# An eight-core attention kernel: where the turn of the softmax weights, the attended product and the output stand in nine pairs of heads

## The edit

In the steps of pairs 2 to 6 and 11 to 14 the turn of the last pair moves behind the scores. In pairs 3 to 6 and 12 to 14 the attended product of the pair two back follows it, and the output product of the pair three back stands behind the keys. Pairs 7 and 15 do two attended products and two outputs, so that the boundary of the two applications finds what it found before. The attended result of the pairs in LAGGED lies in one bank for both heads. ScalarE splits two parts of the next block before it takes the queries, and VectorE does the softmax before it takes the values.

```diff
+    LAGGED = 1, 2, 3, 4, 5, 10, 11, 12, 13
+
-    def attended(h):
+    def attended(s, h):
 
         at = h * TOK
-        return bank(core, (BANK_C, BANK_T)[h])[:, at:at + TOK]
+        return bank(core, BANK_T if h == 1 and s not in LAGGED else BANK_C)[:, at:at + TOK]
...
-    def turn_weights(pe, s):
+    def turn_weights(pe, s, attended_pairs=None):
         pe.wait_ge(weight_done, s + 1)
         if s > 0:
             pe.wait_ge(t_done, s)
-            pe.wait_ge(c_lo_done, HP * s)
+            pe.wait_ge(c_lo_done, HP * (s if attended_pairs is None else attended_pairs))
...
             elif s == 2:
                 queries(pe, s)
-                turn_weights(pe, s - 1)
                 values(pe, s)
                 scores(pe, s)
-                attend(pe, s - 1)
-                output(pe, s - 2)
+                turn_weights(pe, s - 1)
...
-            else:
+            elif s % PAIRS == PAIRS - 1:
                 keys(pe, s)
+                output(pe, s - 3)
                 queries(pe, s)
-                turn_weights(pe, s - 1)
+                turn_weights(pe, s - 1, s - 2)
+                attend(pe, s - 2)
                 values(pe, s)
                 scores(pe, s)
                 attend(pe, s - 1)
                 output(pe, s - 2)
+            else:
+                keys(pe, s)
+                if s != PAIRS + 3:
+                    output(pe, s - 3)
+                queries(pe, s)
+                values(pe, s)
+                scores(pe, s)
+                turn_weights(pe, s - 1, s - 2 if s != PAIRS + 3 else s - 1)
+                if s != PAIRS + 3:
+                    attend(pe, s - 2)
...
             split_high(core, act, s + 1, 0)
+            if s % PAIRS == PAIRS - 1:
+                take_queries(act, s)
+                take_weights(act, s - 1)
+                take_attended(act, s - 2)
+                split_high(core, act, s + 1, 1)
+                exponents(act, s)
+                take_attended(act, s - 1)
+                split_high(core, act, s + 1, 2)
+                split_high(core, act, s + 1, 3)
+                continue
+            split_high(core, act, s + 1, 1)
             take_queries(act, s)
             take_weights(act, s - 1)
-            split_high(core, act, s + 1, 1)
             exponents(act, s)
-            take_attended(act, s - 1)
+            if s != PAIRS + 3:
+                take_attended(act, s - 2)
             split_high(core, act, s + 1, 2)
             split_high(core, act, s + 1, 3)
...
             take_keys(dve, s)
+            if s % PAIRS == PAIRS - 1:
+                rest_of_attended(dve, s - 2)
+            elif not boundary(s):
+                softmax(dve, s)
+                if s != PAIRS + 3:
+                    rest_of_attended(dve, s - 2)
+                take_values(dve, s)
+                continue
             take_values(dve, s)
```

More of the change, by code:

```diff
@@ L749, in attend @@
         for h in range(HP):
-            by_sequence = attended(h).rearrange("p (a b q) -> p b a q", a=NT, b=HB)
+            by_sequence = attended(s, h).rearrange("p (a b q) -> p b a q", a=NT, b=HB)
             for b in range(HB):
@@ L890, in take_attended @@
         for h in range(HP):
-            act.wait_ge(c_made, HP * s + h + 1)
-            act.activation(c[s % 2][0][:, h, :], attended(h), ACT.Identity, bias=col(core, "bias_v", s * HP + h)).then_inc(c_hi_done, 1)
+            act.wait_ge(c_made, HP * (s + 1) if s in LAGGED else HP * s + h + 1)
+            act.activation(c[s % 2][0][:, h, :], attended(s, h), ACT.Identity, bias=col(core, "bias_v", s * HP + h)).then_inc(c_hi_done, 1)
     def scalar(act):
@@ L917, in scalar @@
                 take_queries(act, s)
-                take_weights(act, s - 1)
                 split_high(core, act, s + 1, 0)
                 split_high(core, act, s + 1, 1)
+                take_weights(act, s - 1)
                 exponents(act, s)
-                take_attended(act, s - 1)
                 split_high(core, act, s + 1, 2)
@@ L1017, in rest_of_attended @@
         for h in range(HP):
-            dve.wait_ge(c_hi_done, HP * s + h + 1)
-            dve.scalar_tensor_tensor(c[s % 2][1][:, h, :], attended(h), col(core, "bias_v", s * HP + h),
+            dve.wait_ge(c_hi_done, HP * (s + 1) if s in LAGGED else HP * s + h + 1)
+            dve.scalar_tensor_tensor(c[s % 2][1][:, h, :], attended(s, h), col(core, "bias_v", s * HP + h),
                                      c[s % 2][0][:, h, :].bitcast(F32), ALU.add, ALU.subtract).then_inc(c_lo_done, 1)
@@ L1054, in vector @@
                 softmax(dve, s)
-                rest_of_attended(dve, s - 1)
                 continue
```

## The program it belongs to

```python
def _cross_attention(q_in, kv_in, wq, bq, wk, bk, wv, bv, wo, bo, bias_k, bias_v):
    qh = (q_in @ wq + bq).reshape(b, q_len, H, K)
    kh = (kv_in @ wk + bk).reshape(b, t, H, K)
    vh = (kv_in @ wv + bv).reshape(b, t, H, K)
    kh = jnp.concatenate([kh, jnp.broadcast_to(bias_k, (b, 1, H, K))], axis=1)
    vh = jnp.concatenate([vh, jnp.broadcast_to(bias_v, (b, 1, H, K))], axis=1)
    logits = jnp.einsum('bqhk,bthk->bhqt', qh, kh) / scale
    weights = jax.nn.softmax(logits, axis=-1)
    ctx = jnp.einsum('bhqt,bthk->bqhk', weights, vh).reshape(b, q_len, H * K)
    return ctx @ wo + bo
...
x = res + _cross_attention(h, xf_1, ...)   # then once more on the new x, then the MLP
```

## Where the time went without the edit

| what | value |
|---|---|
| median of 3 runs (lowest to highest) | 267.76 us (267.06 to 297.49) |
| the profiled execution | 266.52 us, span of its slowest core 264.3 us |
| TensorE products, busy | 246.3 us, 93% of the span |
| VectorE, busy | 163.2 us, 62% |
| ScalarE, busy | 145.7 us, 55% |
| GpSimd, busy | 149.2 us, 56% |
| chain that ended last | PE 66%, DVE 15%, DMA 5%, POOL 4% |
| granted TensorE clock, slowest core | 0.994 |

### Profiler output for the unedited kernel

The page is one execution under the profiler, slowest core; times in us unless marked ns, Lnnn a source line. Parts: engine busy times, 40 slices in busy tenths (PEclk is TensorE's granted clock), DMA queues, the critical chain, the costliest instruction groups (busy, mean ns, idle before and its releaser), DMA issues.

```text
span 264.3 us, 5773 instructions; the slowest of 8 cores (260.8 to 264.3 us)
## 1 busy us (share of the span) xinstructions
PE 246.3 (93%) x2228; PEld 221.8 (84%) x2228; DVE 163.2 (62%) x375; ACT 145.7 (55%) x322; POOL 149.2 (56%) x146
## 2 busy tenths in 40 slices
PE   7799999999999889999998998899998989989895
PEld 7488999999998789999997997689566867767795
DVE  4386646466456656546666754793776884896652
ACT  2067756656765466666666543475266582474340
POOL 2156979797775977777767416574110453267302
PEclk9989999999999999999999999999999999999999
DMA  6975299777726196243444013000310000400001
GB/s 107 209 304 195 76 323 282 249 259 240 220 42 228 48 344 209 56 159 149 159 159 161 0 17 144 0 4 1 103 58 0 2 0 2 161 0 2 1 2 40
DMA packets 8096, 31.17 MB, mean 118 GB/s; under 512 B 898, under 2 KB 1542, under 8 KB 5382
## 3 DMA queue, kind: packets, MB, share of 16 engines
q1 hardware_dynamic: 8064, 30.81, 36.6%
q10 hardware_dynamic: 6, 0.00, 0.0%
HBM read 30.55 MB, written 0.26 MB: 117 GB/s over the span
## 4 chain that ended last, share of the span: by engine, by line
PE 66%; DVE 15%; DMA 5%; POOL 4%; issue 4%; ACT 3%; SPq 0%; DVEq 0%; POOLq 0%; ACTq 0%
PE ps L110 8%; PE ps L111 8%; PE ps L112 8%; PE ps L752 5%; PE ps L354 4%; PE ps L731 3%; DMA x<-in_x_rows 3%; PE ps L1306 3%; DMA raw<-in_weights 3%; PE ps L773 2%; PE ps L768 2%; PE ps L769 2%; POOL w_lo L237 2%; DVE score L2029 2%; PE ps L1882 2%
## 5 line engine op out<-in xcount | busy, mean ns | idle before, releaser
L237 POOL TENSOR_TENSOR w_lo<-raw,w_hi 128x512 fp32r<-128x512 f32 x77 | 99.5, 1312 | 41.7 <-ACT w_hi L231 25.1
L231 ACT ACTIVATE w_hi<-raw 128x512 fp32r<-128x512 f32 x77 | 44.8, 626 | 3.1 <-DMA raw<-in_weights 2.7
L296 POOL TENSOR_TENSOR rstd<-spread,minus_half 128x1 f32<-128x1 f32 x14 | 7.8, 558 | 35.5 <-DVE spread L276 35.5
L1014 DVE TENSOR_TENSOR v<-ps,value_shift 128x512 f32<-128x512 f32 x16 | 11.1, 691 | 26.4 <-PE ps L112 26.2
L354 PE MATMUL ps<-ident 128*128 128x128 f32 x180 | 24.2, 280 | 0.0
L859 ACT ACTIVATE q<-ps,cols 128x256 f32<-128x256 f32 x32 | 13.4, 470 | 18.4 <-PE ps L112 15.1
L110 PE MATMUL ps<-h_hi,w_hi 128*128 128x256 f32 x80 | 22.9, 287 | 0.0
L354 PEld LDWEIGHTS ps<-ident 128*128 128x128 f32 x180 | 21.8, 191 | 1.0 <-issue 0.7
L112 PE MATMUL ps<-h_hi,w_lo 128*128 128x256 f32 x80 | 22.4, 281 | 0.0
L111 PE MATMUL ps<-h_lo,w_hi 128*128 128x256 f32 x80 | 22.4, 280 | 0.0
L752 PE MATMUL ps<-weight_t,v 128*128 128x128 f32 x128 | 18.3, 286 | 0.2 <-ACT weight_t L874 0.2
(11 more groups left out here) (198 smaller groups left out, 682.0 us busy)
## 6 DMA issues: line engine op xcount, KB each, us to landing
raw<-in_weights SPq DMA_DIRECT2D x21, 1024.0 KB, 6.1
values_raw<-in_value_rows SPq DMA_DIRECT2D x14, 256.0 KB, 6.9
raw<-in_weights SPq DMA_DIRECT2D x8, 256.0 KB, 9.2
row<-in_row SPq DMA_DIRECT2D x1, 512.0 KB, 10.1
row<-in_row SPq DMA_DIRECT2D x1, 384.0 KB, 10.6
row<-in_row SPq DMA_DIRECT2D x1, 288.0 KB, 7.1
ctx_cols<-in_ctx_cols SPq DMA_DIRECT2D x1, 256.0 KB, 2.8
x<-in_x_rows SPq DMA_DIRECT2D x1, 256.0 KB, 7.8
```

The source lines that it names most:

```text
L231: act.activation(core.w[w % RING][0][:, i, :], core.raw[w % RAW][:, i, :], ACT.Copy).then_inc(core.w_hi_done, 1)
L237: engine.tensor_tensor(lo[:, i, :], core.raw[w % RAW][:, i, :], hi[:, i, :].bitcast(F32), ALU.subtract).then_inc(core.apart_done.get((w, i ...
L1014: dve.tensor_tensor(v[s % 2][:], bank(core, BANK_V).rearrange("p (b n) -> p b n", b=HB), shift, ALU.add).then_inc(v_done, 1)
```

## On the chip

Change in run time: +2.6%.

The changed kernel took 274.5 us (median of 4 runs, 273.34 to 275.32) beside 268.01 us before: 1.0264 times the time, with a 95% interval from 1.0212 to 1.0317. It is about 7 us slower. The spans of the eight cores were 260.8 to 264.3 us before and 267.6 to 273.1 us after; the profile after is of core 3, the one before of core 4. Medians are over all runs; the ratios leave out those in which one die ran at a lower clock than the other, so the two need not agree exactly.

The account below looks back on a forecast made before the run. TensorE was taken as the bound, busy for 7.60 of 7.60 us in a middle pair. The sum was 267.4 - 0.4 (saving) + 2.1 (pair 3) + 0.3 (output waits) = 269.4 us, range 267.2 to 271.2 us.

Parts of the forecast that it names:

- nine times 0.1 us: Changes back to rounded products at the turn: up to 0.1 us each, nine pairs give -0.8 us at best.
- 2.4 less 0.2 us: Pair 3: TensorE stands for 2.4 us, against a wait of 0.2 us that goes away, net +2.1 us.
- the output that waits for the low half of the attended result: Output behind the keys: VectorE's chain 3.26 us, TensorE there after 3.3; wait 0.1 us in some seven pairs, +0.3 us.
- The gap at pair 3: Before pair 3's keys: TensorE stands 2.4 us until GpSimd makes the low part of their weights; net +2.1 us.
- The saving: Turn between scores and attended product: fewer changes between kinds of product; -0.8 us at best, counted as -0.4 us.

Follow-up runs that it names:

- the first four experiments: Against the changed kernel: output behind queries, 270.43 us; filler in pair 3's gap, 273.28; change in second attention alone, 269.75; that with output behind queries, 268.06 us.

## Review

### Why the prediction was wrong

Forecast were 269.4 us, within 267.2 to 271.2; measured were 274.5 us. The direction was right, the size not: about 7 us of loss instead of 1.6 to 2. (Two slips in the sum change nothing in this: nine times 0.1 us are 0.9 and not 0.8 us, and 2.4 less 0.2 us are 2.2 and not 2.1 us.)

- **The main cause, which was mis-sized: the output that waits for the low half of the attended result.** The prediction put the output behind the keys at a wait of 0.1 us in some of seven pairs, 0.3 us in all. It measured 0.58 us in each of seven steps (pairs 4 to 7 and 13 to 15), in which 14 weight loads of TensorE wait for that low half: the output group takes 2.00 us where it takes 1.42 us without a wait, together 4.1 us. With the output moved behind the queries (and ScalarE taking the queries before it splits the next block) no weight load of the output waits for it, the group falls back to 1.42 us, a middle step from 8.12 to 7.54 us, and the attention stage by 3.5 us; the kernel then took 1.5% more than the one before, not 2.6%. The error was a difference of two nearly equal numbers, 3.3 us until TensorE comes and 3.26 us of VectorE's chain, both read from the old order. In the new order, counted from the turn's start on TensorE, the softmax begins after 0.12 us, which the prediction left out, and its chain takes 3.49 us, as ScalarE copies the turned weights ahead of the exponential (0.22 us more): the low half is whole after 3.61 us. TensorE would start the second product with it after 3.19 us, 0.1 us sooner than reckoned. That is 0.42 us of waiting; starting again behind it costs the other 0.16 us, as that product starts 0.05 us after the low half is there and the next one 0.23 instead of 0.12 us behind it. Each shift is small; all of them point the same way.

- **The gap at pair 3 was right in place and size.** Predicted were 2.4 us of idling until GpSimd has the low half of the keys' weights; the trace shows 2.43 us with that releaser, on all cores 2.2 to 2.4 us.

- **What the gap entails was left out: the clock.** Behind the gap the granted clock was 0.50 (1.2 GHz) for about 3 us, and products started 0.21 instead of 0.12 us apart. Of 24 cores in three profiles with the bare gap 19 show it (of the five others four had the same gap of 2.4 us, one had 1.8 us). With eight products of 128 columns put into the gap, whose result nothing reads, none of 16 cores in two profiles shows it; this filler brings the stretch from pair 2 to 3 from 10.82 to 9.36 us on the median core, 1.5 us. "TensorE: Matmul & The Clock Gate" of the Trainium skill says in Part 1 that TensorE's clock is halved after it has idled and that the point at which it turns varies between executions, as the monitor runs freely; by that rule the traces agree, with four cores that kept their clock through the same gap beside others that lost it in the same execution. How much of the 1.5 us reaches the slowest core stays open: the filler alone brought 273.28 us, 1.0259 times (1.0212 to 1.0305) the kernel before on the same chip, against 1.0264 (1.0212 to 1.0317), no difference that can be told.

- **The end of each attention was left out.** Pairs 7 and 15 do two attended products. The second waits for the low half of the first, 0.33 us in each pair by the list of waits, and the last turn waits 0.39 us for it where it waited 0.13 us before the change: 0.9 us in sum.

- **The saving was of the right size and didn't matter.** 0.4 us were counted for the fewer changes between kinds of product; a middle step without waits is 7.54 us against 7.60, so 0.06 us a pair. The output group takes 1.42 us behind the keys, which are rounded products like its own, where it took 1.51 us behind the attended product.

Summed, 4.1 + 2.4 + 1.5 + 0.9 - 0.5 = 8.4 us, of which 0.3 us go off, as the stretch from pair 2 to 3 of the kernel before already had small waits (7.92 us where a middle step took 7.60): 8.1 us, and the stage grew by 8.2 us on the median core. The time of the slowest core grew by about 7 us; that it grew by less is not explained here.

### What to carry to other kernels

When TensorE has no idle time, a new order can only save the seams between products, here 0.06 us a pair, but every consumer that it brings nearer to its producer is a possible wait: time the producer's whole chain in the new order of all engines, for 0.04 us between two chains of 3.3 us is no margin, and seven steps made it the main cause. Work put off leaves a hole where the next weights are made just in time, and a halved clock may follow the hole. A busy share of 99% doesn't exclude a wait inside a group of products: compare the starts with those of the same group elsewhere, and read the waits of the weight loads beside those of the products. And the slowest core may owe part of its time to a fall of the clock somewhere else (here 1.6 us at 253 us): take each core's span apart by stage before the whole difference is put down to the change.

### What the runs showed of the hardware that was not expected

The clock has a third granted value. In the kernel with the output behind the queries and the filler in the gap, core 0 (columns as above):

```profile
40.00:44.00 4.00, 4.00 (x45) 3.84 (x44) 1.21 (x3) 2.00 (x5) 4.00 (x4) 0.96 1.09 265
44.00:48.00 4.00, 4.00 (x34) 3.94 (x31) 2.96 (x8) 3.06 (x7) 2.06 (x3) 0.81 0.91 355
48.00:52.00 4.00, 4.00 (x33) 3.86 (x31) 0.91 (x2) 1.99 (x4) 4.00 (x5) 0.81 0.92 205
...
60.00:64.00 4.00, 4.00 (x46) 3.80 (x46) 2.19 (x6) 2.77 (x8) 2.25 (x2) 1.00 0.78 308
```

TensorE was busy for 4.00 of 4.00 us ahead of it and in it, so it is not the fall behind a gap. A step then takes 8.59 us instead of 7.55. The profiles of the kernel before and of the changed kernel have 1.00 in their middle steps, on every core. The Trainium skill, "TensorE: Matmul & The Clock Gate", Part 1, names a peak-current limiter that takes a die to 13/16 of the clock, 0.8125; the value in the rows agrees, and all four cores of that die show the long step (8.58 or 8.59 us). On the other die the cores show 0.81 for only 4 to 5 us there, and the same step takes 7.87 to 8.11 us. The closed waits aren't needed for the third value. A second profile of the changed kernel, with its waits, was taken on the same chip, and all four cores of the same die show 0.81 there for 15 us, about 167 to 182 us, which is behind this stage. The kernel before on that chip has a mean clock of 0.989 or less on at least two cores of that die in each of eleven executions, where on the chip of the first four experiments no core in thirteen executions has less than 0.994. Whether the closed waits bring the fall into the middle steps was not tried.
